# A sorted graph kernel on one core: slots of the first 16 columns worked out alone, and a node stage run two steps deep

## The diff under test

Sorting: the ten comparisons of oh10 become one tensor_tensor against iota, which waits for iota alone. The scan waits for the twelfth constant and no longer for the memset of acc, and so does ScalarE's first copy. The slots of columns 0 to 15 are worked out by ten instructions of their own (first_places), the first batch is staged, and the other 141 columns follow (other_places) before the second batch. The two matmuls of the totals move on TensorE from ahead of the first batch's hidden features to behind them.

Node stage: `written_pairs` has no loop. The residual and the deviation run one iteration ahead of the norm and the turning, and these one ahead of the rest. The turned rows have two buffers, in the ring that the sweeps use. TensorE does pre of the next pair right behind turn_x and ahead of new_x, and ScalarE does p1_out ahead of gate_out and x_out.

```diff
@@ sorting, VectorE
-                for q in range(NB):
-                    ins = v.tensor_scalar(oh10[:, q, :], blk[:, :], float(q), None, ALU.is_equal)
-                link(v, ins)
-                v.wait_ge(pool_c, 14)
+                v.wait_ge(pool_c, 6)
+                link(v, v.tensor_tensor(oh10[:, :, :], blk[:, :].unsqueeze(1).to_broadcast([EP, NB, EC]),
+                                        iota[0:EP, 0:NB].unsqueeze(2).to_broadcast([EP, NB, EC]), ALU.is_equal))
+                v.wait_ge(pool_c, 12)
...
+                def places(cols):
+                    link(v, v.tensor_tensor(inc[:, :, cols], inc[:, :, cols], oh10[:, :, cols], ALU.mult))
+                    link(v, v.tensor_reduce(slot[:, cols], inc[:, :, cols].rearrange("p b c -> p c b"), AX.X, ALU.add))
...
+                def first_places():
+                    cols, size = slice(0, NS), [EP, NB, NS]
+                    link(v, v.tensor_tensor(past[:, :, cols], inc[:, :, cols], paired[:, :].unsqueeze(2).to_broadcast(size), ALU.is_ge))
+                    v.tensor_tensor(inc[:, :, cols], inc[:, :, cols], off[:, :].unsqueeze(2).to_broadcast(size), ALU.add)
...
+                    places(cols)
+
+                def other_places():
+                    cols = slice(NS, EC)
...
+                    places(cols)
+                first_places()
 
                 def rows(b, h):
                     cols = bass.ds(b * NS, NS)
+                    if isinstance(b, int) and b == 1:
+                        other_places()
@@ sorting, ScalarE
-                        act.wait_ge(pool_c, 14)
+                        act.wait_ge(pool_c, 12)
@@ sorting, TensorE
-                pe.wait_ge(pool_c, 14)
-                pe.wait_ge(rowtot_ready, 1)
-                pe.matmul(ps[:, 3, 0:NB], ones[0:EP, :], rowtot[:, :], start=True, stop=True)
-                pe.matmul(ps[0:EP, 4, 0:NB], below[0:EP, 0:EP], rowtot[:, :], start=True, stop=True).then_inc(base_ready, 1)
-
+                pe.wait_ge(pool_c, 12)
...
                     mm.then_inc(hf_ready, 1)
+                    if isinstance(b, int) and b == 0:
+                        pe.wait_ge(rowtot_ready, 1)
+                        pe.matmul(ps[:, 3, 0:NB], ones[0:EP, :], rowtot[:, :], start=True, stop=True)
+                        pe.matmul(ps[0:EP, 4, 0:NB], below[0:EP, 0:EP], rowtot[:, :], start=True, stop=True).then_inc(base_ready, 1)
@@ node stage
-        xT = sb("xT", [P, 4, GE], scope=nodes)
+        xT2 = ring[:, 0:2 * 4 * GE].rearrange("p (u c e) -> p u c e", u=2, c=4)
+
+        def written_pairs(eng, *stages):
+
+            last = max(lag for lag, _ in stages)
+            for i in range(NB // 2 + last):
+                for lag, step in stages:
+                    if 0 <= i - lag < NB // 2:
+                        step(i - lag)
...
-                pairs(v, (1, squares), (2, table_row), (1, keep_p1), (0, residual), (0, norm), (1, gated))
+                written_pairs(v, (2, squares), (3, table_row), (2, keep_p1), (1, norm), (0, residual), (2, gated))
...
-                    after(act, xg_ready, q)
-                    act.activation(xT[:, :, :], psX, ACT.Copy).then_inc(xT_ready, 1)
+                    after(act, xg_ready, q - 1)
+                    act.activation(xT2[:, q % 2, :, :], psX, ACT.Copy).then_inc(xT_ready, 1)
...
-                pairs(act, (1, lengths), (1, p0_out), (1, gate_hidden), (2, keep_self), (0, deviation), (1, part_out),
-                      (1, gate_out), (0, x_out), (1, p1_out))
+                written_pairs(act, (2, lengths), (2, p0_out), (2, gate_hidden), (2, part_out), (3, keep_self), (2, p1_out), (2, gate_out),
+                              (1, x_out), (0, deviation))
...
-                pairs(pe, (1, pre), (2, turn_self), (1, gate1), (1, part), (1, gate2), (0, turn_x), (1, new_x))
+                written_pairs(pe, (2, gate1), (3, turn_self), (2, part), (2, gate2), (1, turn_x), (1, pre), (2, new_x))
```

More of the change, by code:

```diff
@@ L277, in _ @@
                 link(v, v.scalar_tensor_tensor(off[:, :], start[:, :], float(GE), off[:, :], ALU.mult, ALU.add))
-                for q in range(NB):
-                    ins = v.tensor_scalar(past[:, q, :], inc[:, q, :], paired[:, q:q + 1], jump[:, q:q + 1], ALU.is_ge, ALU.mult)
-                link(v, ins)
-                for q in range(NB):
-                    ins = v.scalar_tensor_tensor(inc[:, q, :], inc[:, q, :], off[:, q:q + 1], past[:, q, :], ALU.add, ALU.add)
-                link(v, ins)
@@ new lines, in first_places @@
+                def first_places():
+                    cols, size = slice(0, NS), [EP, NB, NS]
+                    link(v, v.tensor_tensor(past[:, :, cols], inc[:, :, cols], paired[:, :].unsqueeze(2).to_broadcast(size), ALU.is_ge))
+                    v.tensor_tensor(inc[:, :, cols], inc[:, :, cols], off[:, :].unsqueeze(2).to_broadcast(size), ALU.add)
+                    link(v, v.tensor_tensor(past[:, :, cols], past[:, :, cols], jump[:, :].unsqueeze(2).to_broadcast(size), ALU.mult))
+                    link(v, v.tensor_tensor(inc[:, :, cols], inc[:, :, cols], past[:, :, cols], ALU.add))
+                    places(cols)
@@ new lines, in other_places @@
+                def other_places():
+                    cols = slice(NS, EC)
+                    for q in range(NB):
+                        ins = v.tensor_scalar(past[:, q, cols], inc[:, q, cols], paired[:, q:q + 1], jump[:, q:q + 1], ALU.is_ge, ALU.mult)
+                    link(v, ins)
+                    for q in range(NB):
+                        ins = v.scalar_tensor_tensor(inc[:, q, cols], inc[:, q, cols], off[:, q:q + 1], past[:, q, cols], ALU.add, ALU.add)
+                    link(v, ins)
+                    places(cols)
@@ L855, in squares @@
                     after(v, n1_ready, q)
-                    v.tensor_tensor(sq[:, :, :], xT[:, 1:4, :], xT[:, 1:4, :], ALU.mult).then_inc(sq_ready, 1)
+                    v.tensor_tensor(sq[:, :, :], xT2[:, q % 2, 1:4, :], xT2[:, q % 2, 1:4, :], ALU.mult).then_inc(sq_ready, 1)
                     v.wait_ge(sq_ready, q * 3 + 1)
@@ L950, in pre @@
                     after(pe, p1_copied, q)
-                    pe.matmul(psP0[:, 0:GE], wpre0[:, :], xT[:, 0, :], start=True, stop=True)
+                    pe.matmul(psP0[:, 0:GE], wpre0[:, :], xT2[:, q % 2, 0, :], start=True, stop=True)
                     for k in range(2):
                         for c in range(3):
-                            mm = pe.matmul(psP1[:, k, P * c:P * c + P], xT[:, 1 + c, P * k:P * k + P], wpre1[:, :], start=True, stop=True)
+                            mm = pe.matmul(psP1[:, k, P * c:P * c + P], xT2[:, q % 2, 1 + c, P * k:P * k + P], wpre1[:, :], start=True, stop=True)
                     mm.then_inc(pre_ready, 1)
@@ L960, in gate1 @@
                     for h in range(2):
-                        pe.matmul(psG[:, GE * h:GE * h + GE], wg1[:, 0, P * h:P * h + P], xT[:, 0, :], start=True, stop=False)
+                        pe.matmul(psG[:, GE * h:GE * h + GE], wg1[:, 0, P * h:P * h + P], xT2[:, q % 2, 0, :], start=True, stop=False)
                         mm = pe.matmul(psG[:, GE * h:GE * h + GE], wg1[:, 1, P * h:P * h + P], n1T[:, :], start=False, stop=True)
@@ L1003, in row_out @@
                     sp.dma_start(tab_d[bass.ds(q * GE, GE), :].rearrange("(k p) w -> p k w", p=P), tabrow[:, :, :]).then_inc(tab_out, 16)
-                pairs(sp, (0, row_out))
+                written_pairs(sp, (0, row_out))
                 sp.wait_ge(tab_out, 16 * (NB // 2))
@@ L1011, in keep_x1 @@
                     gp.tensor_copy(x1[:, bass.ds(q * 2, 2), :], x1c[:, :, :]).then_inc(x1_copied, 1)
-                pairs(gp, (0, keep_x1))
+                written_pairs(gp, (0, keep_x1))
         nodes.close()
```

12 lines of the change are left out of this document (5 added, 7 removed).

## What the kernel has to compute

```python
# layer 0: attention; src is the segment, dst the neighbour
emb = x @ W + b
e = exp(leaky_relu((emb @ a[:512])[src] + (emb @ a[512:])[dst], 0.1))
x1 = layernorm(x + segment_sum(e[:, None] * emb[dst], src) / segment_sum(e, src)[:, None])
# layer 1, on nodes: x1 = 128 scalars and 128 vectors of 3
pre = irrep_linear(x1, W_pre0, b_pre0, W_pre1)
n1 = sqrt(sum(vectors ** 2) / 3)
g = silu(concat(scalars, n1) @ W_g1 + b_g1) @ W_g2 + b_g2
self_x = irrep_linear(merge(g[:, :128], vectors * g[:, 128:, None]), W_nd0, b_nd0, W_nd1)
# layer 1, on edges
w = ssp(edge_attr @ W_f1) @ W_f2 * (ssp(s0 @ W_s1) @ W_s2)   # s0 from pre of both ends
out = segment_sum(w * products(self_x[neighbour], edge_sh), segment) + self_x
x2 = layernorm(x1 + irrep_linear(out, W_o0, b_o0, W_o1) + x1)
```

## Baseline

| | us |
|---|---|
| profiled execution, its own time | 1171.3 |
| span of its profile | 1169.6 |
| sorting, up to the first scatter | 31.3 |
| sorting, from there to the end of the block | 207.7 |
| sweep 1 | 230.3 |
| node stage | 78.7 |
| sweep 2 | 587.0 |
| end | 34.6 |

### One profiled run, no edit

One profiled execution on the slowest core, in us unless ns is written; L12 is line 12 of the kernel. 1 busy time (PEld: TensorE's weight loads), 2 busy tenths in 40 slices (PEclk: granted clock), 3 DMA queues, 4 the chain that ended last, 5 costly groups with the idle time before them and its releaser, 6 DMA issues. The chain is left out here.

```text
span 1169.6 us, 23040 instructions
## 1 busy us (share of the span) xinstructions
PE 907.8 (78%) x5587; PEld 623.7 (53%) x5588; DVE 833.4 (71%) x2120; ACT 511.1 (44%) x1484; POOL 731.0 (63%) x768
## 2 busy tenths in 40 slices
PE   1315644449999997675699999999999999999973
PEld 1203322225555553564476777776777776777753
DVE  8441001137777776673599999999999999999967
ACT  1113211012323232463466666666666666666630
POOL 2777777757777773010677777777777777777610
PEclk9998766869999999898799999999999999999997
DMA  9300101157878785012655555555555555555402
GB/s 346 87 15 25 34 24 33 52 162 240 243 240 239 238 240 118 30 65 84 205 171 175 176 168 170 177 165 167 182 164 169 173 171 169 178 164 170 146 4 90
DMA packets 107466, 171.54 MB, mean 147 GB/s; under 512 B 36038, under 2 KB 79162, under 8 KB 107292
## 3 DMA queue, kind: packets, MB, share of 16 engines
q0 software_dynamic: 31584, 122.92, 33.5%
q1 hardware_dynamic: 72060, 46.71, 13.1%
q10 hardware_dynamic: 3776, 1.38, 0.5%
HBM read 151.61 MB, written 19.35 MB: 146 GB/s over the span
## 5 line engine op out<-in xcount | busy, mean ns | idle before, releaser
L749 PE MATMUL ps<-ring,aw 128*128 128x512 f32 x332 | 185.8, 648 | 23.0 <-DVE aw L697 14.3
L1093 POOL DMA_INDIRECT ring<-tab_d,ed x166 | 160.5, 967 | 66.3 <-issue 31.6
L408 POOL DMA_INDIRECT slots_d<-stage,stage_pos x157 | 153.3, 977 | 71.4 <-issue 48.7
L666 POOL DMA_INDIRECT ring<-xt_d,ed x166 | 158.8, 957 | 58.4 <-issue 43.0
L1103 POOL TENSOR_TENSOR dot<-ring,ed 128x768 f32<-128x768 f32 x83 | 122.2, 1472 | 108.7 <-issue 88.3
L1135 PE MATMUL ps<-oh,mm_sb 128*128 128x128 f32 x1328 | 184.1, 282 | 4.9 <-DVE acc L1276 4.9
L1135 PEld LDWEIGHTS ps<-oh,mm_sb 128*128 128x128 f32 x1328 | 161.1, 192 | 23.3 <-issue 17.7
L1197 ACT ACTIVATE ohs<-oh,ed 128x128 f32<-128x128 f32 x498 | 161.5, 389 | 0.0
L1228 ACT ACTIVATE S_sb<-ps 128x512 f32<-128x512 f32 x166 | 90.1, 595 | 115.3 <-PE ps L1184 115.3
L1137 PE MATMUL ps<-ohs,mm_sb 128*128 128x384 f32 x332 | 134.7, 488 | 0.0
L1251 DVE TENSOR_TENSOR ps<-S_sb,ps 128x1024 f32<-128x1024 f32 x83 | 102.0, 1229 | 19.1 <-ACT S_sb L1228 18.3
(11 more groups left out here) (210 smaller groups left out, 1799.9 us busy)
## 6 DMA issues: line engine op xcount, KB each, us to landing
ilb<-f_d SPq DMA_DIRECT2D x83, 128.0 KB
ed<-slots_d SPq DMA_DIRECT2D x166, 38.0 KB, 3.5
tab_d<-tabrow SPq DMA_DIRECT2D x5, 896.0 KB, 3.7
f_d<-ft SPq DMA_DIRECT2D x83, 38.0 KB
slots_d<-fill SPq DMA_DIRECT2D x7, 418.0 KB, 4.4
ring<-xt_d,ed POOLq DMA_INDIRECT x166, 4.0
hcat<-f_d SPq DMA_DIRECT2D x83, 32.0 KB
s0b<-f_d SPq DMA_DIRECT2D x83, 32.0 KB
```

Of the source, the lines that this page charges most:

```text
L408: g.indirect_dma_start(slots_d[:, :], bass.IndirectOffsetOnAxis(ap=stage_pos[:, h, k:k + 1], axis=0), stage[:, h, k, :], None).then_inc(sc ...
L666: gp.indirect_dma_start(xg[:, c, k, :], None, xt_d[:, :], bass.IndirectOffsetOnAxis(ap=ed[:, c, k, JD:JD + 1].bitcast(I32), axis=0))\
L749: pe.matmul(ps[:, 2 * u, :], aw[:, r, k, :], xg[:, c, k, 0:D], start=(alone or k == 0), stop=(alone or k == 1))
L1093: gp.indirect_dma_start(xj[:, r, k, :], None, tab_d[:, :], bass.IndirectOffsetOnAxis(ap=ed[:, c, k, JD:JD + 1].bitcast(I32), axis=0))\
```

## Forecast, written ahead of the run

It took the late first scatter to bound the sorting stage, and engines waiting in turn the node step. Front 12.6 plus node stage 5.2 gave 17.8 us off, 1153.5 or 1156.1 by starting time; forecast 1155 us, range 1147 to 1163.

## On the chip

The edit saved 1.5% of the run time.

| | before | change |
|---|---|---|
| median, us | 1173.93 (1171.5 to 1177.24) | 1156.58 (1155.13 to 1158.0, 4 executions) |
| ratio | | 0.985, 95% interval 0.9821 to 0.988 |
| profiled execution, its own time | 1171.3 | 1157.98 |
| span of its profile | 1169.6 | 1156.2 |
| first scatter | 31.3 | 17.9 |

17.4 us faster, where 17.8 were summed up. (The stages are cut at the first load of each sweep, the first instruction of the node stage and the first of the end, so some lengths differ by a few tenths from the table ahead of the change.) The two profiles, 13.3 us apart, tell another story at first sight. The first scatter is 13.4 us sooner, the scatters take 1.1 us longer, the unedited sweeps differ by 1.9 and 1.1 us, and the node stage, from which 5.2 us should have come, gave 0.3. Both halves have to be looked at.

What follows compares the result with a forecast made beforehand.

Steps and rivals of the forecast that it cites:

- The comparisons and the count: Sorting front: one comparison runs from 3.74 to 5.54 us, not held by the memset; after the scan totals could start at 9.7.
- Rival A: Sorting front: memset holds comparison or scan, or edge rows land late; train starts about 22.2, 1157 to 1160 us; chance 0.13.
- The totals begin there, 0.9 later than they could; this is the price of the move: Sorting front on PE: totals queue behind the first batch's features, starting at 10.6 us instead of 9.7.
- The slots of 16 columns and the first scatter: Sorting front: slots take 2.7 us from 13.4, batch staged at 17.3, first scatter at 18.4 instead of 31.29, 12.9 us earlier.
- Beside the train: Sorting stage: VectorE's 141-column instructions beside GpSimd's scatters slow these by 0 to 2.3 us, taken as 0.3.
- The ring: Node stage: waits through table_row, its store, p1_out, gate_out, x_out, pre and new_x set a step of 11.65 us instead of 12.96.
- The floor of 10.7: Node stage: VectorE's 10.06 us and some 0.6 of handoffs bound the step if the ring doesn't; gain then 9 us.
- 4 x 1.31 = 5.2 us: Node stage: gain from four shorter steps between five pairs; range of the term 0.5 to 9 us.
- A node step above 12.8 would make it wrong: Node stage: sign against the forecast, which expected 11.4 to 12 us from one pair's squares to the next.
- B: Node stage: stores landing at 5 us keep the step at 12.9, front gain alone remains, 1158 to 1161 us; chance 0.15.
- C: Whole kernel: little moves, front gains 6 us and the node stage nothing, 1165 to 1168 us; chance 0.08.
- D: Node stage: store landings of about 9.8 us or more make the program slower by over 0.5%; chance 0.02.

Runs made afterwards that it cites:

- e1_front: The change's sorting part alone, with the node stage of the kernel before; 1164.17 us, ratio 0.9915 to the kernel before.
- e2_node: The change's node stage alone, with the sorting of the kernel before; 1167.52 us, ratio 0.9933 to the kernel before.
- e10_one_row: The change with GpSimd's copy of the new states held until VectorE's hb of two steps on is written, tabrow's one buffer kept; 1160.42 us, ratio 0.9869.
- e7_totals_first: The change with the two matmuls of the totals moved back ahead of the first batch's features; 1156.99 us, ratio 0.9867.
- c1_again: The change itself, unaltered, run and profiled again; 1155.59 us, ratio 0.9832 to the kernel before.
- e6_no_split: The change with the other columns' places worked out right behind those of the first 16; 1166.84 us, ratio 0.9945.
- e4_two_rows: The change with two buffers and two semaphores for tabrow, so p1_out skips waiting for the previous pair's store; 1156.88 us, ratio 0.9839.
- c5_again: Repeat run of the change with two tabrow buffers and GpSimd's copy of the new states held behind hb; 1152.98 us, ratio 0.9816.
- e3_fill: The change with twelve unread transposes of the identity filling PE's wait ahead of pre; 1155.91 us, ratio 0.9838.

## Review

### Why the prediction was right, and where its sum was off

**The total.** 1155 was forecast, 1156.58 measured, and 1155.59 when the same kernel ran again; the range held both. Some of that closeness is luck: by the ratios of e1_front and e2_node the front is worth 10 us and the node stage 8, where the sum had 12.6 and 5.2. Each is off by about the width of its interval, and in opposite directions.

**The comparisons and the count** were right to 0.1 us: 1.80 from 3.74, and no hold by the memset. This is where the rule of the Trainium skill's page "SBUF — State Buffer", section "SBUF: two separate sides", was put into the prediction; the trace agrees, with 1.80 and 3.43 us beside the memset for instructions with two inputs. Rival A is answered by that for the comparison and the scan. But the rival was looked for at the wrong instruction: not the comparison is exposed, but the cast ahead of it, which has one input and was held for 4.92 us in e10_one_row.

**"The totals begin there, 0.9 later than they could; this is the price of the move"** was mis-sized, and it is no fixed price. The totals begin at 9.97 instead of 10.6, since their weight load overlaps the features' last matmuls; free of the features they begin at 9.71 (e7_totals_first), for 9.7 in the sum. So the move costs them 0.3 us in the first profile, and 0.5 in c1_again, where the edge rows land 0.26 later. At the first scatter it costs nothing, since with the totals ahead the features are last (0.1 us later in e7_totals_first). The two chains were worked out one by one; the price of putting one ahead of the other is what the later of the two loses. What the sum didn't say is that the move hangs the first scatter on the landing of the edge rows.

**The slots of 16 columns and the first scatter**: 17.86 for 18.4, second batch 29.1 for 29.3, third 53.2 for 54.6, no stop of the train. By e6_no_split the split carries the front, 11.6 of 13.4 us. Each edit undone alone costs 11.6 and 4.1, which is more than both bring together: without the split the comparison is worth only 31.3 - 29.5 = 1.8 us, since e6_no_split still spends 2.8 us (13.20 to 16.02) on ten instructions of their own for the first 16 columns.

**Beside the train** was put at 0.3 of a possible 2.3 us and was 1.1: the 157 scatters took 202.4 instead of 201.3. The train's line above has a longest scatter of 1.64 us, where the earlier trace rows have 1.21. It stands beside the 141-column multiply, and 0.9 of the 1.1 us lie in the first eight scatters, which run beside the 141-column instructions:

```profile
22.60 1.63 DVE L280 TENSOR_TENSOR inc<-inc,oh 128x1410 f32<-128x1410 f32 x1
23.42 1.64 POOL L424 DMA_INDIRECT slots_d<-stage,stage_pos  x1 [0.30 <-issue]
```

The loss of 2.5 us that the prediction named beside its sum, for the ten comparisons, did not come: they run from 16.96 to 19.68, and the first two scatters, beside them, are 0.2 us longer than before. The front is thus 13.4 - 1.1 = 12.3 by the traces, for 12.6.

**The node step.** The ring was the right ring. In c1_again, over one step:

```profile
492.59 0.96 DVE L906 COPY tabrow<-ps 128x768 f32<-128x768 f32 x1 [0.44 <-PE ps L1011]
...
496.91 1.04 POOL L1036 COPY x<-x1c 128x1024 f32<-128x1024 f32 x1 [10.42 <-DVE x1c L875]
497.16 1.99 DVE L852 SCALAR_TENSOR_TENSOR hb<-acc,rcp,xt 128x512 f32<-128x512 f32 x2
497.68 0.81 ACT L932 ACTIVATE tabrow<-ps 128x768 f32<-128x768 f32 x1 [0.62 <-DMA tab_d<-tabrow]
498.39 0.83 ACT L947 ACTIVATE gT<-ps,bg 128x256 f32<-128x256 f32 x2
499.10 1.03 ACT L919 ACTIVATE ring<-ps 128x1024 f32<-128x1024 f32 x1
...
500.18 0.30 PEld L976 LDWEIGHTS ps<-ring,wpre 128*128 128x128 f32 x2 [1.79 <-ACT ring L919]
...
501.95 0.30 PEld L1009 LDWEIGHTS ps<-wnd,gT 128*128 128x128 f32 x2
```

p1_out starts 5.09 us after table_row, released by the store; gate_out and x_out follow at 0.71 each, since ScalarE overlaps more than the 0.15 allowed; then 1.08 to pre's load, 1.77 to new_x's load, and 2.10 to the next table_row at 504.05: 11.46 for 11.65. In the next step (504.05 to 515.47) VectorE is busy for only 6.90 us, having no residual left to do, and the step still takes 11.42: the ring, and not VectorE's work, sets it. The floor of 11.4 where copy and hb exclude each other was right (e4_two_rows: 11.38). The floor of 10.7 came out as 10.80 (c5_again), but by its third middle step it is the other one that the prediction had at 10.7, PE's own work with one wait for x_out. With ring and floor 0.07 apart, taking away either alone gives at most 0.1 in the first two middle steps, and both give 0.4 to 0.7.

**"The fill before them and the drain behind them hold one pair's chain as before"** and **"4 x 1.31 = 5.2 us"** is the term that was mis-sized. With the clock held the four steps gave 49.9 - 44.1 = 5.8 us (before and e2_node), the last 1.36 of it, and the whole stage 78.6 - 72.2 = 6.4 by the same two profiles. Against the mean of the three old profiles, 79.4, it is 7.2, but e1_front's has a fallen last step. The medians say 8, give or take 2.5. That no term allowed for a fall of the clock is the other half: a fallen middle step costs 1.6, the last one 1.7. Over the six profiles with the change's own node code (without e3_fill) the stage's mean is 74.0, and the gain 5.4, so that 5.2 comes out close by two misses that offset each other.

**"A node step above 12.8 would make it wrong"** was read off the first profile and would have been a false verdict. The condition should have said at which granted clock.

**Rivals** B (stores land after 3.7 us in the change as well), C and D did not happen. (By the prediction's own terms a loss of 18.5 us needs landings of some 9.6 us, not 9.8; nothing hangs on it.) The sweeps, forecast as before, moved between executions of unedited code by as much as the node term of the sum: sweep 1 from 228.5 to 234.8 us and sweep 2 from 586.9 to 591.3 over the fourteen profiles. So the sign "a sweep that changed by over 3 us", which did not show between the first two profiles (1.9 and 1.1), could have shown without any cause in the change.

### What to carry to other kernels

Where a queue of fixed pace (here 157 scatters) ends a stage, work out the input of its first item alone; everything else can follow behind it. Then ask what that first item hangs on now: here it became the landing of one load. When a ring of waits and an engine's own work lie within 1% of each other, expect little in the steady step from taking away either alone, and look for the third bound under both. Judge a stage from several profiled executions and with the granted clock beside each step: one profile of this change would have said that half of it does nothing.

### What the hardware did that was not expected

- PE's clock in the node stage differs between executions of one kernel: 0.87 in three middle steps of the change's first profile, 1.00 in the same steps of c1_again. The old order has no wait ahead of pre in a middle step and kept 1.00 there in its three profiles; the new order with one buffer and without the fill has one of 1.5 to 2 us, and the clock fell in a middle step in two of these seven profiles (the change's first and e10_one_row). It fell in none of the four with a shorter wait: 1.11 us with two buffers, 0.24 to 0.57 with the fill. Seven and four profiles are too few to put this down to the wait. It fell behind a wait of 1.95 us and was held behind one of 1.96 (c1_again, at 488.73), so the length of that wait alone does not decide, and what does stays open. In the last step the clock fell with the old order too (e1_front: 12.06 us at 0.91, for 11.10 at 1.00 before).
- The exclusion of VectorE and GpSimd has changed its victim: before, GpSimd's copy took 1.58 us beside VectorE and hb its 1.42; in the change the copy takes 1.04 and hb 1.99.
- GpSimd's memset held a one-input VectorE instruction to its end (4.92 us for a cast of 0.34) and left two-input ones alone (1.80 and 3.43, unchanged). The cast was free when it began at 3.36 to 3.42, in nine profiles, and caught when it began at 3.74, in one.
- After the move on TensorE the first scatter follows ScalarE's first copy, which waits for the edge rows, at 12.1 us where the cast is free. That landing moved by 0.7 us between executions (ScalarE's copy at 5.77 to 6.47), and the first scatter with it, 17.9 to 18.6.
